# A layer's differences along the features: shifted tiles on VectorE and GpSimd in place of transposes and difference matrices

### What does this kernel compute?

```python
def _grad(f, axis):
    fm = jnp.moveaxis(f, axis, -1)
    g = (jnp.roll(fm, -1, -1) - jnp.roll(fm, 1, -1)) * 0.5
    g0 = (-3.0 * fm[..., 0] + 4.0 * fm[..., 1] - fm[..., 2]) * 0.5
    gN = (3.0 * fm[..., -1] - 4.0 * fm[..., -2] + fm[..., -3]) * 0.5
    ...
def _grad2(f, axis):
    fm = jnp.moveaxis(f, axis, -1)
    g = jnp.roll(fm, -1, -1) - 2.0 * fm + jnp.roll(fm, 1, -1)
    g0 = 2.0 * fm[..., 0] - 5.0 * fm[..., 1] + 4.0 * fm[..., 2] - fm[..., 3]
    gN = 2.0 * fm[..., -1] - 5.0 * fm[..., -2] + 4.0 * fm[..., -3] - fm[..., -4]
    ...
Af = A_grid[None] * f[:, None]
Bf = B_grid[None] * f[:, None]
gradv_Af = _grad(Af[:, 0], 1) + _grad(Af[:, 1], 2)
gradvv_Bf = _grad2(Bf[:, 0], 1) + _grad2(Bf[:, 1], 2) + _grad(_grad(Bf[:, 2], 2), 1) + _grad(_grad(Bf[:, 2], 1), 2)
df = -gradv_Af + gradvv_Bf * 0.5
f_new = f + df * dt[:, None, None]
return jnp.maximum(f_new, 0.0)
```

### What does the change do?

The grids for the feature axis are loaded untransposed. For each group VectorE multiplies x by the three grids (with the factors -0.5, 0.5 and 0.5 folded in) into tiles that are two columns wider, and fills their two border columns by extrapolation, five short instructions. GpSimd then forms the first differences as one subtraction of shifted views, and the second difference by four instructions. TensorE keeps the two products along the tokens (`b0f` and `mix`). VectorE adds GpSimd's sum to TensorE's before the step. The orders of all engines are new; in it the feed-forward bias preparation (`ff_split.0`, `ff_split.1`) stands after `norm3.0`, the angles of `ada` and the masks stand elsewhere, and one matrix fewer is loaded.

```diff
+            def stencil(t):
+                pool.wait_ge(s["wide"], t + 1)
+                pool.wait_ge(s["a0f"], t + 1)
+                g = group(t)
+                linked(pool.tensor_tensor(slopes[:, g, :, :], wide[:, g, :, 2:D + 2], wide[:, g, :, 0:D], ALU.subtract))
+                pool.tensor_tensor(mix[:, g, :], mix[:, g, :], a0f[:, g, :], ALU.subtract).then_inc(s["mix"], 1)
+                linked(pool.tensor_tensor(f1[:, g, :], f1[:, g, :], wide2[:, g, 2:D + 2], ALU.add))
+                linked(pool.tensor_tensor(f1[:, g, :], f1[:, g, :], wide2[:, g, 0:D], ALU.add))
+                linked(pool.tensor_tensor(f1[:, g, :], f1[:, g, :], wide2[:, g, 1:D + 1], ALU.subtract))
+                pool.tensor_tensor(f1[:, g, :], f1[:, g, :], wide2[:, g, 1:D + 1], ALU.subtract).then_inc(s["f1_base"], 1)
...
             def l1a(t):
-                dve.wait_ge(s["f0T"], t + 1)
+                dve.wait_ge(s["y_acc"], E * (t + 1))
                 dve.wait_ge(s["in_later"], 16)
-                for dst, grid in ((b2fT, "B2T"), (a1fT, "A1T"), (b1fT, "B1T")):
-                    last = dve.tensor_tensor(dst[:, group(t), :], tiles_of(GRID[t], t), mat(grid).unsqueeze(1).to_broadcast([128, SIZES[t], S]), ALU.mult)
-                last.then_inc(s["prodT"], 1)
-
-            def l1b(t):
-                dve.wait_ge(s["t1"], t + 1)
-                dve.wait_ge(s["a0f"], t + 1)
-                dve.tensor_tensor(mix[:, group(t), :], tiles_of(SLOPE[t], t, SLOPE_AT[t]), a0f[:, group(t), :], ALU.subtract).then_inc(s["mix"], 1)
+                g = group(t)
+                for dst, grid, factor in ((wide[:, g, 0, :], "A1", -0.5), (wide[:, g, 1, :], "B2", 0.5), (wide2[:, g, :], "B1", 0.5)):
+                    last = dve.scalar_tensor_tensor(dst[:, :, 1:D + 1], x[:, g, :], factor, mat(grid).unsqueeze(1).to_broadcast([128, SIZES[t], D]),
+                                                    ALU.mult, ALU.mult)
+                chain(last)
+                two, one = wide[:, g, :, :].rearrange("p b k d -> p (b k) d"), wide2[:, g, :]
+                first_two, above = bend[:, g, :, :].rearrange("p b k e -> p (b k) e"), bend2[:, :, g, :]
...
+                dve.tensor_tensor(first_two, inner(two, 0), inner(two, 1), ALU.subtract)
+                dve.tensor_tensor(above[:, 0, :, :], inner(one, 0), inner(one, 2), ALU.add)
+                chain(dve.scalar_tensor_tensor(above[:, 1, :, :], inner(one, 1), 6.0, inner(one, 3), ALU.mult, ALU.add))
+                dve.scalar_tensor_tensor(two[:, :, 0:D + 2:D + 1], first_two, 3.0, inner(two, 2), ALU.mult, ALU.add)
+                dve.scalar_tensor_tensor(one[:, :, 0:D + 2:D + 1], above[:, 0, :, :], 4.0, above[:, 1, :, :], ALU.mult, ALU.subtract).then_inc(s["wide"], 1)
             def l1c(t):
                 dve.wait_ge(s["df"], t + 1)
                 dve.wait_ge(s["in_rows"], 32)
+                dve.wait_ge(s["f1_base"], t + 1)
+                chain(dve.tensor_tensor(f1[:, group(t), :], tiles_of(GRID[t], t), f1[:, group(t), :], ALU.add))
                 for b, g in enumerate(batches(t)):
-                    last = dve.scalar_tensor_tensor(f1[:, g, :], tiles_of(GRID[t], t)[:, b, :], dt_row[:, g:g + 1], x[:, g, :], ALU.mult, ALU.add)
+                    last = dve.scalar_tensor_tensor(f1[:, g, :], f1[:, g, :], dt_row[:, g:g + 1], x[:, g, :], ALU.mult, ALU.add)
...
-            def l1a(t):
-                pe.wait_ge(s["y_acc"], E * (t + 1))
+            def l1(t):
+                pe.wait_ge(s["b0f"], t + 1)
+                pe.wait_ge(s["mix"], t + 1)
...
-                turned(GRID[t], 0, x, t, "f0T")
-                for b, g in enumerate(batches(t)):
-                    last = pe.matmul(tiles_of(SLOPE[t], t, SLOPE_AT[t])[:, b, :], b2fT[:, g, :], mat("gradT"), start=True, stop=True)
-                last.then_inc(s["t1"], 1)
...
-                pe.matmul(flat(to), mat("hgrad2T"), flat(b0f[:, group(t), :]), start=True, stop=False, skip_group_check=True)
-                for b, g in enumerate(batches(t)):
-                    pe.matmul(to[:, b, :], a1fT[:, g, :], mat("ngradT"), start=False, stop=False, skip_group_check=True)
-                    pe.matmul(to[:, b, :], b1fT[:, g, :], mat("hgrad2T"), start=False, stop=False, skip_group_check=True)
-                pe.matmul(flat(tiles_of(GRID[t], t)), mat("gradT"), flat(mix[:, group(t), :]), start=False, stop=True, skip_group_check=True).then_inc(s["df"], 1)
+                pe.matmul(to, mat("hgrad2T"), b0f[:, group(t), :], start=True, stop=False)
+                pe.matmul(to, mat("gradT"), mix[:, group(t), :], start=False, stop=True).then_inc(s["df"], 1)
```

More of the change, by code:

```diff
@@ L83 @@
[L83 to L94, removed]
-    "act": """
[L96 to L104, removed]
@@ L105 @@
-    "dve": """
[L106 to L116, removed]
@@ L117 @@
-    "pool": """
[L118 to L121, removed]
+        warm.19 warm.20 warm.21 warm.22 warm.23 embed warm.24 warm.25 warm.26 joined hyper1 warm.27 warm.29 warm.28 warm.31 style1 style2 norm0.0
@@ new lines @@
+        adapter.0 adapter.1 adapter.2 adapter.3 warm.30 warm.33 warm.32 warm.35 warm.34 warm.37 warm.36 warm.39 warm.38 first.0.0.0 first.0.0.1
+        logits.0 norm0.1 first.0.1.0 first.0.1.1 second.0.0 first.0.2.0 first.0.2.1 gateT.0 second.0.1 first.0.3.0 first.0.3.1 logits.1 bias2.0
+        second.0.2 first.0.4.0 first.0.4.1 second.0.3 norm0.2 first.0.5.0 first.0.5.1 second.0.4 first.0.6.0 first.0.6.1 second.0.5 first.0.7.0
+        first.0.7.1 second.0.6 first.1.0.0 first.1.1.0 gateT.1 second.0.7 first.1.2.0 first.1.3.0 second.1.0 bias2.1 first.1.4.0 first.1.5.0
@@ new lines @@
+        second.1.1 logits.2 first.1.6.0 first.1.7.0 second.1.2 second.1.3 l1.0 first.2.0.0 gateT.2 second.1.4 second.1.5 ada first.2.1.0 first.2.2.0
+        cond_x.0 second.1.6 second.1.7 bias2.2 project.0.0 project.0.1 second.2.0 sel.0.0 vee.0 sel.0.1 second.2.1 scores.0 scores.1 first.2.3.0
+        first.2.4.0 scores.2 scores.3 second.2.2 second.2.3 scores.4 scores.5 first.2.5.0 first.2.6.0 second.2.4 second.2.5 first.2.7.0 l1.1
+        second.2.6 second.2.7 probsT.0 scores.6 scores.7 cond_x.1 probsT.1 project.1.0 project.1.1 probsT.2 l1.2 vee.1 probsT.3 sel.1.0 sel.1.1
@@ new lines @@
+        probsT.4 values.0 values.1 values.2 values.3 scores.8 scores.9 cond_x.2 probsT.5 scores.10 project.2.0 project.2.1 ctx.0 probsT.6 sel.2.0
+        sel.2.1 cxT.0 scores.11 probsT.7 values.4 values.5 values.6 values.7 scores.12 scores.13 probsT.8 ctx.1 probsT.9 scores.14 scores.15 probsT.10
+        cxT.1 vee.2 x2.0 probsT.11 values.8 values.9 values.10 values.11 x2.1 probsT.12 probsT.13 ctx.2 probsT.14 cxT.2 probsT.15 norm3.0 values.12
+        values.13 values.14 values.15 x2.2 norm3.1 ctx.3 ffn1.0 cxT.3 ffn1.1 x2.3 norm3.2 ffn2.0 ffn1.2 norm3.3 ffn2.1 x3T.0 ffn1.3 x3T.1 down.0
@@ new lines @@
+        ffn2.2 expert.0 down.1 ffn2.3 x3T.2 up.0 expert.1 x3T.3 down.2 up.1 expert.2 down.3 up.2 expert.3 up.3""",
+    "act": """
+        preload_ln joined softplus1 split.0 softplus2 preload_exp.1 preload_exp.0 split.1 first.0.0.0 first.0.0.1 split.2 split.3 gates.0 first.0.1.0
+        first.0.1.1 first.0.2.0 first.0.2.1 split.4 split.5 split.6 first.0.3.0 first.0.3.1 split.7 gates.1 first.0.4.0 first.0.4.1 first.0.5.0
+        first.0.5.1 first.0.6.0 first.0.6.1 first.0.7.0 first.0.7.1 first.1.0.0 first.1.1.0 first.1.2.0 first.1.3.0 first.1.4.0 first.1.5.0
+        first.1.6.0 gates.2 angles first.1.7.0 first.2.0.0 first.2.1.0 first.2.2.0 high_qk.0.0 high_qk.0.1 sel.0.0 sel.0.1 first.2.3.0 first.2.4.0
+        soft.0 first.2.5.0 first.2.6.0 first.2.7.0 soft.1 soft.2 soft.3 soft.4 probsT.0 probsT.1 high_qk.1.0 high_qk.1.1 probsT.2 probsT.3 sel.1.0
+        probsT.4 soft.5 soft.6 ctx.0 probsT.5 high_qk.2.0 high_qk.2.1 soft.7 probsT.6 sel.2.0 cxT.0 probsT.7 soft.8 ctx.1 soft.9 probsT.8 soft.10
+        probsT.9 soft.11 probsT.10 cxT.1 soft.12 probsT.11 soft.13 ctx.2 soft.14 probsT.12 probsT.13 soft.15 cxT.2 probsT.14 probsT.15 ctx.3 norm3.0
+        norm3.1 preload_ffn.0 ffn1.0 cxT.3 ffn1.1 norm3.2 norm3.3 ffn1.2 x3T.0 ffn1.3 down.0 x3T.1 expert.0 down.1 x3T.2 expert.1 down.2 x3T.3
+        expert.2 down.3 expert.3""",
@@ new lines @@
+    "dve": """
+        ids ids2.0 ids2.1 stats0.0 embed hyper1 norm0.0 style1 angles.0 angles.1 squares stats1.0 softplus1 softplus2 split.0 slope.0 style.0 low.0
+        stats0.1 split.1 norm0.1 stats0.2 adapter gates1.0 split.2 split.3 gates2.0 weigh.0.0 stats1.1 angles.2 slope.1 style.1 gateT.0 angles.3
+        norm0.2 weigh.0.1 low.1 split.4 gates1.1 bias2.0 weigh.0.2 gates2.1 split.5 split.6 split.7 weigh.0.3 stats1.2 weigh.0.4 selectors mask
+        weigh.0.5 slope.2 weigh.0.6 style.2 gateT.1 weigh.0.7 products.0 bias2.1 weigh.1.0 low.2 weigh.1.1 gates1.2 gates2.2 weigh.1.2 weigh.1.3
+        step.0 stats2.0 gateT.2 weigh.1.4 weigh.1.5 norm2.0 ada cond_x.0 weigh.1.6 weigh.1.7 bias2.2 low_qk.0.0 low_qk.0.1 products.1 sel.0.0 sel.0.1
```

(36 more changed lines are left out.)

27 lines of the change are left out of this document (8 added, 19 removed).

### Where does the old version spend its time?

How to read it: one execution, slowest core, us unless ns; L and a number is a source line. 1 busy time by engine, 2 the same in 40 slices (tenths; PEclk the granted TensorE clock), 3 DMA queues, 4 the chain that set the end, 5 groups by cost and what they waited for, 6 DMA issues and landing times.

```text
span 126.8 us, 3376 instructions; the slowest of 8 cores (125.4 to 126.8 us)
## 1 busy us (share of the span) xinstructions
PE 114.7 (90%) x1210; PEld 102.4 (81%) x1210; DVE 94.3 (74%) x325; ACT 77.2 (61%) x195; POOL 58.8 (46%) x75
## 2 busy tenths in 40 slices
PE   5858999999979999999998999999999999999900
PEld 4647969999969999999987999997777888998600
DVE  1379899689595886965699867769999889643691
ACT  6314585843925359747699167884799989524700
POOL 8944240300000009129999979757856851100150
PEclk9997579999999999999999999999999999999995
DMA  0699999997878981000000000000000000000002
GB/s 0 186 228 261 250 248 291 235 323 197 292 225 257 291 249 59 0 5 0 0 5 0 3 5 0 0 0 5 3 3 5 0 5 0 0 0 5 0 0 83
DMA packets 10144, 11.79 MB, mean 93 GB/s; under 512 B 1344, under 2 KB 6784, under 8 KB 10000
## 3 DMA queue, kind: packets, MB, share of 16 engines
q1 hardware_dynamic: 9984, 11.55, 32.7%
q10 hardware_dynamic: 144, 0.03, 0.1%
HBM read 11.31 MB, written 0.26 MB: 91 GB/s over the span
## 4 chain that ended last, share of the span: by engine, by line
PE 56%; SPq 16%; DMA 10%; DVE 9%; issue 4%; ACT 3%; DVEq 0%
PE bank L1062 14%; DMA dt_row<-in_dt 10%; SPq L331 7%; PE bank L1162 6%; PE bank L1217 3%; PE bank L1043 3%; PE bank L1223 3%; SPq L336 3%; PE bank L1044 3%; PE bank L1047 3%; SPq L332 3%; PE bank L1176 3%; PE bank L1152 2%; PE bank L1110 2%; DVE w_in L734 2%
## 5 line engine op out<-in xcount | busy, mean ns | idle before, releaser
L848 ACT ACTIVATE hid<-bank,cols 128x128 f32<-128x128 f32 (+1 forms) x96 | 30.3, 409 | 14.4 <-PE bank L1047 14.3
L1062 PE MATMUL bank<-w_in,hid 128*128 128x128 f32 x256 | 31.9, 277 | 0.0
L1062 PEld LDWEIGHTS bank<-w_in,hid 128*128 128x128 f32 x256 | 30.1, 192 | 0.2
L375 POOL TENSOR_TENSOR rstd<-var_eps,minus_half 128x1 f32<-128x1 f32 (+1 forms) x17 | 10.4, 612 | 31.8 <-DVE var_eps L523 26.1
L1043 PE MATMUL bank<-hs_hi,w_parts 128*128 128x128 bf16 (+1 forms) x96 | 20.5, 242 | 1.2 <-DVE w_parts L637 0.9
L1044 PE MATMUL bank<-hs_hi,w_parts 128*128 128x128 bf16 (+1 forms) x96 | 20.5, 242 | 0.0
L1047 PE MATMUL bank<-hs_lo,w_parts 128*128 128x128 bf16 (+1 forms) x96 | 20.4, 241 | 0.0
L392 POOL TENSOR_TENSOR bias<-bias,mask_f 128x512 f32<-128x512 f32 x16 | 19.9, 1275 | 0.0
L418 POOL TENSOR_TENSOR w_in<-w_in,mx 128x512 f32<-128x512 f32 x16 | 16.7, 1048 | 3.1 <-DVE mx L742 2.9
L650 DVE SCALAR_TENSOR_TENSOR x<-bank,gate,x 128x128 f32<-128x128 f32 x32 | 10.5, 347 | 5.5 <-PE bank L1062 4.6
L399 POOL TENSOR_TENSOR xn<-x,mats 128x128 f32<-128x128 f32 (+1 forms) x3 | 1.7, 552 | 24.5 <-DVE x L650 22.3
(11 more groups left out here) (211 smaller groups left out, 232.2 us busy)
## 6 DMA issues: line engine op xcount, KB each, us to landing
w_in<-in_w SPq DMA_DIRECT2D x8, 512.0 KB, 10.4
mats<-in_later_mats SPq DMA_DIRECT2D x1, 1488.0 KB, 13.2
rows<-in_rows SPq DMA_DIRECT2D x1, 512.0 KB, 10.7
x<-in_x SPq DMA_DIRECT2D x2, 128.0 KB, 6.5
out<-w_parts SPq DMA_DIRECT2D x4, 64.0 KB, 1.6
mats<-in_style_mats SPq DMA_DIRECT2D x1, 224.0 KB, 5.0
mats<-in_first_mats SPq DMA_DIRECT2D x1, 164.0 KB, 4.7
expert_w<-in_expert_w SPq DMA_DIRECT2D x1, 64.0 KB, 4.6
```

Of the source, the lines that this page charges most:

```text
L848: last = act.activation(hid[:, m % HID_RING, at], banks[HIDDEN[m % 2]][:, at], ACT.Relu, bias=col("exp_b1", e * FC + PER_BANK[t] * p + c))
L1062: last = pe.matmul(tiles_of(Y, t, e % TOGETHER[t] * N[t])[:, b, :], hid[:, m % HID_RING, c0:c0 + S], w_in[:, 1, e, c * D:(c + 1) * D], sta ...
```

### How long did it take before?

| What | Before |
| --- | --- |
| Median of 3 runs (128.26 to 128.88) | 128.88 us |
| Profiled execution, its own time | 128.57 us |
| Its span, slowest core | 126.8 us |
| TensorE busy (matmul) | 114.7 us, 90% |
| VectorE busy | 94.3 us, 74% |
| ScalarE busy | 77.2 us, 61% |
| GpSimd busy | 58.8 us, 46% |
| Span of the 8 cores | 125.4 to 126.8 us |
| GpSimd busy from 34 to 42 us | 0.00 us of 8.00 |
| GpSimd busy from 58 to 69 us | 11.00 us of 11.00 |

### Did it help?

The kernel now needs 0.83% more time.

| What | Before | After |
| --- | --- | --- |
| Median of 20 runs each | 128.76 us | 129.62 us |
| Ratio after to before | | 1.0083, 95% interval 1.0065 to 1.0102 |
| Profiled execution, its own time | 128.57 us | 129.05 us |
| Its span, slowest core | 126.8 us | 127.3 us |
| VectorE busy | 94.3 us | 101.0 us |

The kernel became 0.8% slower. The ratio compares the means of the fast runs (20 before, 19 after; the 20th, 131.24 us, was in the slow state), and so differs from the 0.7% between the two medians. The page of the changed kernel: busy time, the clock, and the chain that ended last.

The account below looks back on a forecast made before the run. The prediction took TensorE to set the pace where the change acts. From 128.9 us it subtracted 3.9 us of gain and added back 1.5 us for longer chain and load: 126.5 us, range 124.2 to 129.2.

Parts of the forecast that it names:

- TensorE set the pace: Expert products: TensorE runs without a gap, so every matmul taken out moves what follows; 28 records' removal worth 3.1 us.
- The moved bias preparation: Feed-forward bias preparation moved to the end: TensorE's 0.91 us stand for the weight split goes, taken as 0.8 us gain.
- the longer chain and the load: Per group, 2.5 us more latency and about 3 us more VectorE and GpSimd work each, mostly hidden; 1.5 us taken back.
- The last chain: Last group, last accumulation to clamp: 4.4 us before, estimated 2.5 us more latency from the added VectorE and GpSimd steps.
- The other side: Attention stretch: chain and VectorE load both exposed, giving back 2.5 us each, ending at 130.0 us; slower by over 0.5%: 0.17.
- the whole gain of 3.9 us: Whole kernel: 3.1 us from matmuls removed on TensorE plus 0.8 us from the moved bias preparation.

### Why was the prediction wrong?

126.5 us was predicted, with 124.2 to 129.2 as the range; 129.62 us was measured, against 128.76 us before.

The main cause: the differences along the features cost more on VectorE and GpSimd than they were worth on TensorE. With the five border instructions and the final addition left out on VectorE, the changed kernel fell from 129.62 to 127.8 us; with GpSimd's four additions left out too, to 127.07. The added work is thus worth 2.5 us, 1.8 of it VectorE's. Putting 24 of the 28 removed matmul records back raised the changed kernel by 1.4 us only.

Like cores (core 4 before; core 0 in the other two), cut at the end of the first group's last accumulation, the end of the experts and the start of the last group's conditioned tile, show where (us):

| Stretch | Before | After, without the added work | After |
| --- | --- | --- | --- |
| Head, to the first group's last accumulation | 46.1 | 45.0 | 44.9 |
| To the end of the experts | 36.4 | 33.2 | 34.6 |
| To the last conditioned tile | 6.1 | 8.0 | 9.1 |
| To the end | 36.9 | 38.0 | 38.1 |

- The prediction let TensorE set the pace, so that every matmul taken out moves what follows, worth 3.1 us: this is the step that failed. With 1.8 us of those matmuls left out of the kernel before, and nothing else changed, it took 128.72 us against 128.72. In the new order, 2.7 us of them put back cost 1.4 us by the medians and 1.0 us on like cores. TensorE's row in the kernel before had no gap where these matmuls of the first group stand, yet it had slack: once it was earlier, it waited 0.45 us for VectorE's normalized tile and started the next transposes at 54.33 us instead of 54.34 (core 4), as VectorE took up the grid product at 50.84 us in both. A row without gaps showed that it was fed just in time, not that it set the pace. And it was not without gaps: at 69.61 us on the slowest core it had stood 0.57 us for VectorE's accumulation. The Trainium skill, "Perfetto Trace Analysis", section "Identifying the Most-Contended Engine", names the engine with the highest occupancy, and judges TensorE by its flops and the busy share of its weight loads. By that share TensorE (81%, VectorE 74%) would be the one to relieve; the run without the matmuls shows no gain here, and the run decides.
- The moved bias preparation, taken as 0.8 us of gain: mis-read. The stop of 0.91 us was on core 6 alone; the other seven had TensorE busy for 10.00 of 10.00 us from 30 to 40 us. The head did get 1.2 us shorter on like cores, but not by this move alone: with the old computation, a part of the new head and the bias preparation moved away, the first group's last accumulation stayed at 46.05 us. Which part of the new order gained the 1.2 us was not found.
- 1.5 us were taken back for the longer chain and the load: mis-sized. The added work alone is 2.5 us. The last chain was named rightly, though 2.5 us were put on it and it grew by 3.0 (6.1 to 9.1 us). Only 1.1 of them are the added work; the other 1.9 stayed without it. More than half of the added work's price, 1.4 us, fell while the experts ran, where the prediction held it hidden. And the load was put in the wrong place: VectorE was busy 13.67 instead of 12.88 us from 92 to 106 us, but 13.67 us also without the added work.
- The other side as the prediction put it, 130.0 us by exposure of chain and load in the attention stretch, is near in its number, and it stood at too small a chance. The number is in part luck: it held the whole gain of 3.9 us and set 5.0 us against it, while on like cores 3.0 us were gained when the experts ended and 4.2 us lost behind.
- A hold between VectorE and GpSimd was not in the sum. The first group's three products took 3.25 us above the masks and 1.80 us without them. Yet moving masks 5 to 8 behind that stencil brought the ratio only from 1.0083 to 1.0048, and the intervals overlap. That run does not price the hold, as it only moved it: the masks then held the same group's normalization.
- The clock: in the changed kernel TensorE stood 1.30 us at 82 us on all cores, and three of eight then had their clock at its low level (0.50, 1.2 GHz) from 83 to 86 us. Core 5, one of them, needed 45.2 us from there to the end (82.07 to 127.3), core 1, with its clock at 1.00 from 84 to 88 us, 44.7 us (81.79 to 126.5). With that gap moved away, by putting the second group's conditioned tile ahead of the last group's products on VectorE, all cores had 1.00 from 84 to 88 us, and the kernel still took 129.3 us.

Open: on like cores the changed kernel also needs 38.1 instead of 36.9 us from the last conditioned tile to the end. No run with the new order moved that (37.8 to 38.1 us at full clock), while the new computation in the old order took 36.9 us there, so it belongs to the order and not to the added work. Which part of the order was not found: with the old order of the units the new place of the bias preparation lengthened this stretch to 38.4 us, but with the new one its return to an early place did not shorten it. Nor was it found what the 1.9 us are that remain of the longer last chain; VectorE's and GpSimd's new order and GpSimd's first difference, which replaces a matmul, are both in them. If the pieces add up, which no run shows, the balance on like cores is 2.6 us for the added work, less 1.0 for the matmuls, less 0.4 for all that is left, the order above all: 1.2 us.

### What carries over to other kernels?

To learn whether an engine sets the pace, take work off it and nothing else: here an engine at 90%, with no gap at that place, had 1.8 us for nothing. Before moving work from a full engine to one that feeds it in program order, price it at the place where the feeder's queue decides what the full engine gets next; five short VectorE instructions and one addition for each of three groups cost 1.8 us. A delay found on one core (the 0.91 us stop) is only a gain if the other cores, which then become the slowest, have it too. And a busier engine in a later stretch is not yet the added work's doing: look at the same stretch with that work left out.
